# Second attention: two heads' plain fp32 scores in the two halves of the array rows, instead of high and low parts of q and k

### Which function is being tuned?

```python
x = _layernorm(x + attention_1(x))            # 16 heads of 8, over 1024 tokens
# attention_2 (x is 2 x 1024 x 128; H, KV, DH = 16, 4, 64; WINDOW = 128)
h = _rmsnorm(x, attn_norm_w)
qkv = h @ qkv_w + qkv_b
q, k, v = split(qkv)                          # 16 heads of q, 4 of k, 4 of v
q, k = _apply_rope(q, sin, cos), _apply_rope(k, sin, cos)
k, v = repeat(k, 4), repeat(v, 4)
logits = einsum('bhqd,bhkd->bhqk', q, k) / sqrt(DH)
logits = where((j > i) | (i - j > WINDOW), -inf, logits)
attn = exp(logits - logaddexp(logsumexp(logits), attn_sink))
x = x + (einsum('bhqk,bhkd->bhqd', attn, v) @ proj_w + proj_b)
x = _layernorm(x + experts(_rmsnorm(x)))      # 32 experts, 4 a token
```

### Which lines change?

The high and low parts of q and k in the second attention are gone, and with them VectorE's steps `q_low` and `k_low`. q is held as two blocks of 128 rows for a group: each block has two heads, one in rows 0 to 63 and one in rows 64 to 127. A group has two transposes in place of four, and ScalarE copies 256 columns in place of 512. `kT` keeps k twice, once in each half of the rows, now as plain fp32. The scores of a head are one fp32 matmul of 64 rows; the two heads of a block write to two banks. Matmuls that waited for the low parts wait for ScalarE's copies. The order of PE's and ScalarE's steps stays as it was.

```diff
--- before.py
+++ after.py
@@ -790,7 +790,7 @@
 
 PE_STEPS = """i0 i1 i2 i3 k0 i4 k1 q0 q1 i5 s0 s1 q2 h10 q3 s2 k2 s3 q4 i6 t0 q5 s4 q6 t1 s5 q7 t2 w0 s6 w1 t3 s7 t4 w2 w3 t5 t6 o0 t7 w4 w5 w6 w7 o1""".split()
 ACT_STEPS = """v0 v1 k0 k1 q0 q1 e0 q2 e1 q3 v2 k2 e2 q4 p0 e3 q5 q6 p1 e4 q7 p2 e5 y0 p3 e6 p4 e7 y1 p5 p6 p7 y2 y3""".split()
-DVE_STEPS = """r0 r1 r2 f0 k0 k1 q0 q1 r3 m0 r4 m1 q2 r5 q3 m2 k2 m3 q4 r6 p0 q5 m4 q6 p1 m5 q7 p2 m6 p3 m7 p4 d6 d7 p5 p6 p7 x0 x1""".split()
+DVE_STEPS = """r0 r1 r2 f0 r3 m0 r4 m1 r5 m2 m3 r6 p0 m4 p1 m5 p2 m6 p3 m7 p4 d6 d7 p5 p6 p7 x0 x1""".split()
 
 SHARED = GROUPS - 2
 
@@ -881,12 +881,11 @@
         rot_a = sb("rot_a", [P, ROTS, 512])
         rot_b = sb("rot_b", [P, ROTS, 512])
 
-        q_rot = sb("q_rot", [P, GROUPS, REP, 2, FDH])
+        q_rot = sb("q_rot", [P, GROUPS, 2, 2, FDH])
         k_rot = sb("k_rot", [P, NEAR, KV, 2, FDH])
-        q_hi = sb("q_hi", [P, 3, REP, P], F32R)
-        q_lo = sb("q_lo", [P, 3, REP, P], F32R)
-
-        kT = sb("kT", [P, KV, NEAR * P], F32R)
+        qT = sb("qT", [P, 3, 2, P])
+
+        kT = sb("kT", [P, KV, NEAR * P])
         v_win = sb("v_win", [P, NEAR, KV * FDH])
         neg_max = sb("neg_max", [P, GROUPS, REP])
         bias = sb("bias", [P, GROUPS, REP])
@@ -918,7 +917,7 @@
 
         TURN_BANK = [(1, 3) if g == GROUPS - 2 else P_BANK for g in range(GROUPS)]
 
-        names = ("hT_ps hT_hi hT_lo item_ps rope rope_read rot rot_first v_sb qT_ps qT_hi qT_lo kT_ps kT_hi kT_lo s_ps negmax bias exp sink_in sink_e "
+        names = ("hT_ps hT_hi hT_lo item_ps rope rope_read rot rot_first v_sb qT_ps qT_hi kT_ps kT_hi s_ps negmax bias exp sink_in sink_e "
                  "den inv weights weights_dve pT_ps0 pT_ps1 pT_sb0 pT_sb1 pv yT_sb proj_ps x1 x2 squares").split()
         z = {n: ctx.enter_context(nc.semaphore("w_" + n)) for n in names}
         block = ctx.enter_context(nc.Block())
@@ -936,7 +935,10 @@
             item = KT_ITEM[i] if kind == "k" else Q_ITEM[i]
             eng.wait_ge(z["rope_read"], item + 1)
             at = 0 if kind == "k" else REP * (i % 2)
-            dst = k_rot[:, i] if kind == "k" else q_rot[:, i]
+            if kind == "q":
+                parts = [r[:, item % ROTS, at * FDH:(at + REP) * FDH].rearrange("p (b m d) -> p b m d", m=2, d=FDH) for r in (rot_a, rot_b)]
+                return eng.tensor_tensor(q_rot[:, i].rearrange("p m b d -> p b m d"), parts[0], parts[1], ALU.add)
+            dst = k_rot[:, i]
             both = [r[:, item % ROTS, at * FDH:(at + REP) * FDH].rearrange("p (h d) -> p h d", d=FDH).unsqueeze(2).broadcast_to([P, REP, 2, FDH])
                     for r in (rot_a, rot_b)]
             return eng.tensor_tensor(dst, both[0], both[1], ALU.add)
@@ -965,7 +967,7 @@
                 if g >= 3:
 
                     act.wait_ge(z["s_ps"], g - 2)
-                nc.scalar.copy(q_hi[:, g % 3].rearrange("p a n -> p (a n)"), ps[:, QT_BANK[g], :]).then_inc(z["qT_hi"], 1)
+                nc.scalar.copy(qT[:, g % 3].rearrange("p a n -> p (a n)"), ps[:, QT_BANK[g], 0:2 * P]).then_inc(z["qT_hi"], 1)
 
             def k_high(n):
                 act.wait_ge(z["kT_ps"], n + 1)
@@ -1025,16 +1027,6 @@
                 v.tensor_tensor(dst[:, :, :, 0], src[:, :, :, 1], st[:, :, :, 0], ALU.mult).then_inc(z["rope"], 1)
                 v.tensor_tensor(dst[:, :, :, 1], src[:, :, :, 0], st[:, :, :, 1], ALU.mult).then_inc(z["rope_read"], 1)
 
-            def q_low(g):
-                v.wait_ge(z["qT_hi"], g + 1)
-                hi = q_hi[:, g % 3].rearrange("p a n -> p (a n)")
-                v.tensor_tensor(q_lo[:, g % 3].rearrange("p a n -> p (a n)"), ps[:, QT_BANK[g], :], hi, ALU.subtract).then_inc(z["qT_lo"], 1)
-
-            def k_low(n):
-                v.wait_ge(z["kT_hi"], n + 1)
-                low = kT[FDH:P, :, n * P:n * P + P]
-                v.tensor_tensor(low, ps[FDH:P, KT_BANK[n], :].rearrange("p (a n) -> p a n", a=KV), low, ALU.subtract).then_inc(z["kT_lo"], 1)
-
             def sum_up(g):
 
                 v.wait_ge(z["sink_e"], g + 1)
@@ -1091,7 +1083,7 @@
             def first_queries(i):
                 rotated(v, "q", i).then_inc(z["rot_first"], 1)
 
-            steps = {"r": rope, "f": first_queries, "k": k_low, "q": q_low, "m": maxima, "d": share_out, "p": p_copy, "x": residual}
+            steps = {"r": rope, "f": first_queries, "m": maxima, "d": share_out, "p": p_copy, "x": residual}
             for step in DVE_STEPS:
                 steps[step[0]](int(step[1:]))
 
@@ -1106,7 +1098,7 @@
                 o, tok = ps[:, ITEM_BANK[i], :], slice(tile * P, tile * P + P)
                 if i == 6:
 
-                    pe.wait_ge(z["kT_lo"], NEAR)
+                    pe.wait_ge(z["kT_hi"], NEAR)
                 mm(o, bias_sel[:], bias_of(bias_rows, "L0_ffn_qkv_b", at.start, 512), start=True, stop=False)
                 pe.wait_ge(z["hT_hi"], 1)
                 mm(o, hT_hi[:, tok], w_hi[:, at], start=False, stop=False)
@@ -1121,9 +1113,9 @@
                     pe.wait_ge(z["rot_first"], 1)
 
                 if g > 1:
-                    pe.wait_ge(z["qT_lo"], g)
-                for n in range(REP):
-                    m = tr(ps[:, QT_BANK[g], n * P:(n + 1) * P], q_rot[:, g, n].rearrange("p a d -> p (a d)"), ident[:])
+                    pe.wait_ge(z["qT_hi"], g)
+                for n in range(2):
+                    m = tr(ps[:, QT_BANK[g], n * P:(n + 1) * P], q_rot[:, g, n].rearrange("p b d -> p (b d)"), ident[:])
                 m.then_inc(z["qT_ps"], 1)
 
             def k_turn(n):
@@ -1141,20 +1133,19 @@
                     pe.wait_ge(z["exp"], REP * (g - 1))
                 else:
 
-                    pe.wait_ge(z["kT_lo"], 2)
+                    pe.wait_ge(z["kT_hi"], 2)
                     pe.wait_ge(z["v_sb"], 2)
                 if g == KV:
-                    pe.wait_ge(z["kT_lo"], NEAR)
+                    pe.wait_ge(z["kT_hi"], NEAR)
                     pe.wait_ge(z["v_sb"], NEAR)
-                pe.wait_ge(z["qT_lo"], g + 1)
-                keys = kT[:, k, t * P:t * P + 2 * P]
+                pe.wait_ge(z["qT_hi"], g + 1)
+                for b in range(2):
+                    mm(ps[:, 2 * (g % 2) + b, :], ident16[:], mask[:, t, :], start=True, stop=False)
                 for n in range(2):
-                    o = ps[:, 2 * (g % 2) + n, :]
-                    mm(o, ident16[:], mask[:, t, :], start=True, stop=False)
-                    for j in range(2):
-                        r = 2 * n + j
-                        mm(o[:, 256 * j:256 * j + 256], q_hi[:, g % 3, r, :], keys, start=False, stop=False)
-                        m = mm(o[:, 256 * j:256 * j + 256], q_lo[:, g % 3, r, :], keys, start=False, stop=(j == 1))
+                    for b in range(2):
+                        rows = slice(FDH * b, FDH * b + FDH)
+                        m = mm(ps[:, 2 * (g % 2) + b, 256 * n:256 * n + 256], qT[rows, g % 3, n, :], kT[rows, k, t * P:t * P + 2 * P],
+                               start=False, stop=(n == 1))
                 m.then_inc(z["s_ps"], 1)
 
             def turn_weights(g):
@@ -1183,7 +1174,7 @@
                 elif w == 0 and Y_BANK[j] == Y_BANK[j - 1]:
                     pe.wait_ge(z["yT_sb"], j)
                 elif w == 0:
-                    pe.wait_ge(z["qT_lo"], GROUPS)
+                    pe.wait_ge(z["qT_hi"], GROUPS)
                 pe.wait_ge(z[f"pT_sb{w}"], 2 * j + 2)
                 for a in range(2):
                     t, k = divmod(2 * j + a, KV)
```

### What does the profiler show before the change?

How to read it: one execution, slowest core, us unless ns; L and a number is a source line. 1 busy time by engine, 2 the same in 40 slices (tenths; PEclk the granted TensorE clock), 3 DMA queues, 4 the chain that set the end, 5 groups by cost and what they waited for, 6 DMA issues and landing times. The chain is left out here.

```text
span 319.6 us, 6652 instructions; the slowest of 8 cores (315.1 to 319.6 us)
## 1 busy us (share of the span) xinstructions
PE 295.3 (92%) x2395; PEld 141.6 (44%) x2403; DVE 247.0 (77%) x434; ACT 223.1 (70%) x394; POOL 113.1 (35%) x177
## 2 busy tenths in 40 slices
PE   4999999999999999999999999789879998899992
PEld 2434233333332333233323322446568765789982
DVE  0546998998899999998999911457999773999964
ACT  2566588887888788878887899013466852898761
POOL 2600000010004323431443140035476531599972
PEclk9899999999999999999999999879998999999998
DMA  5183214343231000000000000007700000073000
GB/s 133 41 267 106 86 30 135 97 125 101 59 116 26 5 1 3 2 1 3 1 2 2 4 3 0 2 0 177 218 0 2 2 0 2 1 200 99 0 2 16
DMA packets 19404, 16.51 MB, mean 52 GB/s; under 512 B 3064, under 2 KB 17288, under 8 KB 19272
## 3 DMA queue, kind: packets, MB, share of 16 engines
q1 hardware_dynamic: 18268, 15.63, 16.8%
q10 hardware_dynamic: 1104, 0.46, 0.7%
HBM read 12.74 MB, written 3.28 MB: 50 GB/s over the span
## 5 line engine op out<-in xcount | busy, mean ns | idle before, releaser
L381 ACT ACTIVATE e_ring<-ps 128x1024 f32<-128x1024 f32 x128 | 130.2, 1028 | 26.4 <-PE ps L648 24.0
L485 DVE TENSOR_REDUCE neg_parts<-ps 128x2 f32<-128x1024 f32 x114 | 135.7, 1219 | 10.8 <-PE ps L630 10.3
L664 PE MATMUL ps<-e_ring,v_stage 128*32 128x256 f32 x1024 | 81.4, 391 | 0.0
L630 PE MATMUL ps<-k_stack,q_stack 48*128 48x512 bf16 x256 | 49.6, 384 | 1.3 <-ACT m_over L341 0.4
L648 PE MATMUL ps<-q_stack,k_stack 50*128 50x512 bf16 x256 | 49.7, 386 | 0.5 <-DMA q_stack<-shiftT 0.2
L648 PEld LDWEIGHTS ps<-q_stack,k_stack 50*128 50x128 bf16 x256 | 12.2, 92 | 51.9 <-issue 30.7
L664 PEld LDWEIGHTS ps<-e_ring,v_stage 128*32 128x32 f32 x1024 | 20.3, 108 | 31.7 <-issue 30.1
L251 POOL TENSOR_TENSOR o_sum<-o_split 128x72 f32<-128x72 f32 x15 | 4.7, 316 | 79.8 <-ACT o_split L360 72.9
L1413 POOL TENSOR_TENSOR act_lo<-act,act_hi 128x256 fp32r<-128x256 f32 x30 | 23.5, 806 | 2.2 <-ACT act_hi L1442 2.2
L630 PEld LDWEIGHTS ps<-k_stack,q_stack 48*128 48x128 bf16 x256 | 12.5, 93 | 23.2 <-ACT e_ring L381 9.6
L582 PE MATMUL ps<-warm 128*128 128x512 bf16 x62 | 19.9, 443 | 1.3 <-DVE warm L399 1.2
(11 more groups left out here) (238 smaller groups left out, 528.4 us busy)
## 6 DMA issues: line engine op xcount, KB each, us to landing
qk_rows<-parts SPq DMA_DIRECT2D x24, 128.0 KB, 2.0
w_raw<-in_L_ffn_W_up SPq DMA_DIRECT2D x6, 512.0 KB, 6.8
w_raw<-in_L_ffn_W_down SPq DMA_DIRECT2D x6, 256.0 KB, 7.1
k_stack<-qk_rows SPq DMA_DIRECT2D x14, 96.0 KB
q_stack<-qk_rows SPq DMA_DIRECT2D x14, 96.0 KB
parts<-in_L_ffn_W_up SPq DMA_DIRECT2D x4, 256.0 KB, 3.4
w_qkv<-in_L_ffn_qkv_w SPq DMA_DIRECT2D x3, 256.0 KB, 3.8
expert_sel<-in_expert_sel SPq DMA_DIRECT2D x1, 768.0 KB, 6.8
```

Of the source, the lines that this page charges most:

```text
L381: nc.scalar.activation(e_ring[:, i % E_RING], slot(S_ITEM[i]), ACT.Exp).then_inc(z["e_done"], 1)
L485: v.tensor_reduce(neg_parts[:].rearrange("p r t c a -> p (r t c) a")[:, at, :], slot(M_ITEM[b]), AX.X, ALU.max, negate=True).then_inc(z["m ...
L630: m = mm(slot(item)[:, a, :], q_stack[rows, pair, q0:q0 + P], k_stack[rows, pair, 512 * c:512 * c + 512], start=True, stop=not less)
L664: m = mm(ps[row:row + 32, O_BANK + u % 2, at], v_stage[:, kt, 2 * (u // 2) + a, :], e_ring[:, (TILES * u + kt) % E_RING, a, at], start=(fi ...
```

### How fast was the old version?

| | us |
|---|---|
| median of 3 runs | 320.45 (320.23 to 321.6) |
| the profiled execution, slowest core by its own time | 321.38 |
| span of the profiled core (core 6; the cores: 315.1 to 319.6) | 319.6 |
| PE busy / DVE busy / ACT busy / POOL busy, whole span | 295.3 / 247.0 / 223.1 / 113.1 |
| in 215 to 268 us: PE / DVE / ACT / POOL busy | 47.45 / 41.02 / 29.61 / 26.88 |

### What was predicted before the run?

VectorE, over 90% busy, was taken to bound the stretch from 216 to about 247 us, then dense TensorE. Waits 4.0 + transposes 0.9 - scores 0.8 = 4.1 us, from 320.45 to 316.3 us, range 313.5 to 319.3.

### Did it help?

The kernel now needs 1.6% less time.

The changed kernel takes 315.69 us, median of 4 runs (315.5 to 316.06), beside 321.02 us for the kernel before in the same sessions (320.23 to 321.65). The ratio is 0.9836, with a 95% interval of 0.9807 to 0.9866: faster, by 5.3 us.

What follows compares the result with a forecast made beforehand.

Steps and rivals of the forecast that it cites:

- The subtractions' waits: Second attention: TensorE's waits for the low parts of q (2.1 us) and k (1.9 us) vanish, winning 4.0 us.
- VectorE's share of the time: From 216 to about 247 us VectorE was said to be over 90% busy, with TensorE waiting for it.
- something that might take over as what is waited for: If GpSimd's divisions or the exponentials become what is waited for, some 2 us of the gain are left.
- Transposes against dearer scores: Second attention, TensorE: 16 transposes fewer win 0.9 us of 1.8; scores cost 0.1 us more a group, 0.8 us in all.
- The way to slower: Scores' row halves don't overlap: 2.3 us a group, 6.8 us more, kernel 322.3 us; slower by over 0.5% had chance 0.09.

### Why was the prediction right, and where its sum was not?

The time fell by 5.3 us (321.02 to 315.69 us, ratio 0.9836), nearly all of it in the second attention, which went from 52.1 to 46.9 us. The main cause is that two things left the path ahead of the scores: VectorE's eleven subtractions and half of the elements of the sums of q's rotated halves, seven of eight on GpSimd. In the kernel before, leaving out the subtractions alone took the stage to 48.6 us (3.5 us less), narrowing the sums alone to 49.7 us (2.4 us less), and both together to 47.5 us (4.6 of the 5.2 us). The two gains overlap by 1.3 us, since each hides part of the other: with the subtractions gone, TensorE waited 2.9 us for the wide sums.

- **The subtractions' waits, priced at 4.0 us.** The mechanism was right: both waits went. The size was a little high: leaving out the subtractions alone gave 3.5 us. The waits in the trace (2.1 us for q's low part, 1.9 us for k's) are what TensorE stood still for, but behind them stood new ones. With the subtractions left out of the kernel before, TensorE waited 2.9 us for GpSimd's sums, 0.4 us before; in the changed kernel it waited 1.1 us for ScalarE's copy of q and 0.7 us for its copy of v. That 4.0 came so near 3.5 is in part luck: it was read on core 6, whose clock fell in this stretch, and slower matmuls filled part of the wait. On core 1, at full clock, the same waits were 3.4 and 1.9 us, 5.3 us in all, and still only 3.5 us were won. VectorE's share of the time was told a little too high as well: it was busy over 90% only from 224 us on (21.56 of 23 us to 247 us), and 6.18 of 8 us from 216 to 224 us. Putting subtractions of the old duration and the old waits back into the changed kernel cost 2.7 us, though TensorE waited 4.2 us for them. How much of it is VectorE's time and how much the wait for results isn't separated: the run that put back the work alone had both inputs in SBUF, and cost more than the original for another reason.
- **GpSimd's sums: left out of the sum.** This is the step that failed. The prediction named GpSimd only as something that might take over as what is waited for, and overlooked that the same diff halves its sums, 1.35 to 0.76 us each, because q is no longer written twice. By itself this gives 2.4 us (up to 0.3 us of it from the one sum that VectorE does), and 1.1 us on top of the subtractions (48.6 to 47.5 us). GpSimd was busy only 27 of 53 us in this stretch, which is why it looked harmless; but q's sum comes between rope and the transposes, and a division of 1.9 us may stand ahead of it: in the kernel before, one ran from 243.20 to 245.10 us and q's sum started at 245.05 us.
- **Transposes against dearer scores, priced at 0.9 - 0.8 = 0.1 us.** Everything that is left (two transposes fewer a group, copies of 256 columns, the new scores) gave 47.5 - 46.9 = 0.6 us. A group of scores takes 1.60 us from start to start, not the 1.5 us that was estimated nor the 1.40 us of before: a pair of 64-row matmuls takes 0.53 us and not 0.46, and two mask matmuls take 0.53 us (223.28 to 223.81) and not 0.44. Over eight groups that is 1.6 us more for TensorE, so the transposes and shorter copies must have won it back and 0.6 us more; no run separates these three.
- **The way to slower, matmuls in the two halves of the rows one after the other.** It didn't come. Four of them take 1.07 us; at 0.23 us for 128 columns of a lone fp32 matmul, one after the other would be about 1.8 us.

So the forecast of 4.1 us was near the 5.3 us in part by offset: 0.5 us too much for the subtractions, 1.1 us missing for GpSimd and 0.5 us too little for the rest. In the stage that is 4.1 - 0.5 + 1.1 + 0.5 = 5.2 us.

### What carries over to other kernels?

When a diff drops a duplicate of the data, follow the narrower tile back to the engine that writes it, also when that engine is busy only half of the time: what counts is whether its instruction lies between two steps of the path. Here the waits of the engine that sets the end were an upper bound (5.3 us at full clock for a gain of 3.5 us), since the next releaser stood close behind; read them on a core whose clock didn't fall. Then take one cause out of the old kernel, then the other, then both, as the two gains here (3.5 and 2.4 us) gave 4.6 us together. And when the start of a stage wanders by microseconds from core to core, compare the stage's own length on every core: in the kernel before it repeated within 0.3 us where the kernel's time spread by 1.4 us.

### What did the runs show of the hardware?

In these traces VectorE's instructions with two inputs in SBUF stood still until the GpSimd instruction that was running had ended, however small they were. In the kernel before, one of 128x4 elements took 0.14 us elsewhere and 1.72 us here, ending (237.58 us) about where the first of GpSimd's two divisions of some 1.9 us ends:

```profile
235.67 3.74 POOL L932 TENSOR_TENSOR probs<-probs,inv 128x1024 f32<-128x1024 f32 x2
...
235.86 1.72 DVE L1069 TENSOR_TENSOR sink_in<-bias,sink 128x4 f32<-128x4 f32 x1
```

Subtractions with one input in PSUM kept their 0.69 us on average beside the same divisions; with both in SBUF, in the changed kernel with eleven subtractions of constants put on VectorE, those of 64x512 took 1.38 us on average (up to 2.43), and one of them 0.69 us with GpSimd idle. The Trainium skill, "GPSIMD Engine Reference", 1. Specifications, says that GpSimd shares its SBUF interfaces with VectorE and contends with its instructions that have two SBUF inputs; these traces agree (0.14 against 1.72 us). The changed kernel keeps such collisions: a `den` of 128x4 took 1.67 us at 232.01 us. It goes the other way too: GpSimd's division of 128x512, 1.04 us at 256.37 us in the kernel before, took 1.55 us where VectorE's had started 0.05 us ahead of it:

```profile
258.70 0.69 DVE L932 TENSOR_TENSOR probs<-probs,inv 128x512 f32<-128x512 f32 x1
258.75 1.55 POOL L932 TENSOR_TENSOR probs<-probs,inv 128x512 f32<-128x512 f32 x1 [1.34 <-DVE inv L1044]
```

What a fall of TensorE's granted clock cost differed from run to run with what else TensorE waited for. In the kernel before, cores 0 and 1 part in these windows (us, PE, PEld, DVE, ACT and POOL busy, granted clock, DMA share, GB/s), core 0 first:

```profile
236.00:240.00 4.00, 3.95 (x18) 3.23 (x20) 3.97 (x10) 2.50 (x11) 1.45 (x2) 0.67 0.01 2
```

```profile
236.00:240.00 4.00, 3.54 (x26) 2.99 (x24) 3.81 (x10) 2.73 (x11) 1.44 (x2) 1.00 0.01 2
```

Between 2.4 and 1.2 GHz, 0.67 is a mean of both levels; it came after a stretch in which PE was busy 2.09 of 4 us, and core 1 had the same stretch without a fall. The stage took 52.2 us on core 0 and 52.0 us on core 1, so the fall cost at most 0.2 us. The wait took up the rest: core 0 waited 2.2 us for q's low part and core 1 waited 3.4 us. In the changed kernel where each of q's sums was done twice, five cores were 1.1 us slower than three. Core 6, one of the five, and core 4, one of the three, in 232 to 242 us:

```profile
232.00:242.00 10.00, 7.62 (x47) 5.12 (x46) 9.46 (x16) 6.98 (x28) 8.41 (x8) 0.89 0.00 2
```

```profile
232.00:242.00 10.00, 7.85 (x53) 5.19 (x53) 9.46 (x18) 6.85 (x25) 8.40 (x8) 1.00 0.00 1
```

On core 6 the fall came behind TensorE's idle time of 2.04 us. All eight cores part the same way: the five that took 50.3 us had a mean clock of 0.97 over the stage, the three that took 49.1 to 49.2 us had 1.00. With the eleven subtractions of constants on VectorE it was four cores with 0.97 and 52.3 to 52.5 us, and four with 1.00 and 51.8 us. No run set the clock by itself, so that it made these differences is read from this split and not tried.
